# Other places for the transposes, memory rounds and router steps among the attention heads of a fused attention and expert kernel

**Trace summary.** How to read it: one execution, slowest core, us unless ns; L and a number is a source line. 1 busy time by engine, 2 the same in 40 slices (tenths; PEclk the granted TensorE clock), 3 DMA queues, 4 the chain that set the end, 5 groups by cost and what they waited for, 6 DMA issues and landing times.

```text
span 1968.4 us, 34932 instructions
## 1 busy us (share of the span) xinstructions
PE 1878.9 (95%) x9240; PEld 969.7 (49%) x9241; DVE 1031.4 (52%) x1989; ACT 983.5 (50%) x1919; POOL 923.7 (47%) x1131
## 2 busy tenths in 40 slices
PE   6799999999999999999999899999999999999995
PEld 5344445444544454445333454555555555555552
DVE  5677777887788777877887152122212221222111
ACT  3366776677667766776676532322332233233320
POOL 3532566676666656665644550333333333333342
PEclk9899999999999999999999999999999999999998
DMA  6423234533453335333442796777777777777779
GB/s 191 119 57 84 71 94 127 152 107 95 128 150 107 94 126 152 107 83 118 139 149 74 272 360 234 143 142 142 141 145 140 143 139 144 142 142 140 146 162 201
DMA packets 158486, 275.59 MB, mean 140 GB/s; under 512 B 28640, under 2 KB 64736, under 8 KB 155552
## 3 DMA queue, kind: packets, MB, share of 16 engines
q0 software_dynamic: 41392, 106.96, 26.9%
q1 hardware_dynamic: 108688, 147.61, 26.6%
q10 hardware_dynamic: 8288, 19.58, 2.9%
HBM read 143.55 MB, written 136.27 MB: 142 GB/s over the span
## 4 chain that ended last, share of the span: by engine, by line
PE 76%; DVE 11%; ACT 4%; DMA 3%; issue 3%; SPq 1%; POOL 1%; DVEq 0%; POOLq 0%
PE ps_gu L1886 22%; PE ps_pv L1194 10%; PE ps_exp L1181 8%; PE ps_max L1167 7%; PE ps_y L1905 7%; DVE mx L957 7%; PE ps_y L1909 4%; PE ps_x L1865 4%; PE ps_misc L1087 3%; ACT prob L707 2%; PE ps_misc L1136 1%; DMA out<-yt 1%; PE ps_misc L1101 1%; PE ps_misc L1075 1%; PE ps_misc L1058 1%
## 5 line engine op out<-in xcount | busy, mean ns | idle before, releaser
L957 DVE TENSOR_REDUCE mx<-ps_max 128x2 f32<-128x1024 f32 x512 | 617.8, 1220 | 175.8 <-PE ps_max L1167 161.5
L707 ACT ACTIVATE prob<-ps_exp 128x512 f32<-128x512 f32 x1024 | 584.8, 597 | 162.3 <-PE ps_exp L1181 142.7
L1181 PE MATMUL ps_exp<-qs,ks 98*128 98x512 bf16 x1024 | 392.8, 385 | 20.5 <-ACT prob L707 16.4
L1886 PE MATMUL ps_gu<-wts_sb,xT 128*128 x1152 | 402.7, 493 | 0.6 <-issue 0.4
L1582 POOL DMA_INDIRECT out<-yt,idx x72 | 112.4, 1560 | 471.6 <-ACT yt L1655 464.9
L1167 PE MATMUL ps_max<-ks,qs 96*128 96x512 bf16 x1024 | 310.6, 385 | 10.1 <-DVE mx L957 6.3
L1759 DVE COPY hT<-ps_h 128x384 f32<-128x384 f32 x88 | 49.1, 558 | 468.6 <-PE ps_h L1895 468.6
L1886 PEld LDWEIGHTS ps_gu<-wts_sb,xT 128*128 128x128 f32 x1152 | 207.6, 190 | 169.8 <-issue 55.6
L1194 PE MATMUL ps_pv<-prob,vs 128*32 128x512 f32 x2048 | 250.3, 607 | 0.0
L1645 ACT ACTIVATE gs<-ps_gu 128x192 f32<-128x192 f32 x176 | 58.1, 330 | 370.5 <-PE ps_gu L1886 370.4
L1181 PEld LDWEIGHTS ps_exp<-qs,ks 98*128 98x128 bf16 x1024 | 99.8, 98 | 200.5 <-ACT prob L707 86.5
(11 more groups left out here) (191 smaller groups left out, 2148.3 us busy)
## 6 DMA issues: line engine op xcount, KB each, us to landing
xt<-rows_by_expert SPq DMA_DIRECT2D x144, 264.5 KB, 2.8
dnr_sb<-in_dnr SPq DMA_DIRECT2D x144, 128.0 KB, 2.6
qk_parts<-parts POOLq DMA_DIRECT2D x112, 120.0 KB, 3.6
qs<-qk_parts SPq DMA_DIRECT2D x64, 192.0 KB, 3.0
wts_sb<-in_wts ACTq DMA_DIRECT2D x12, 1024.0 KB, 8.3
x_sb<-in_x SPq DMA_DIRECT2D x16, 512.0 KB, 4.6
qs<-qk_parts SPq DMA_DIRECT2D x64, 128.0 KB, 3.0
x_plus_memory<-am SPq DMA_DIRECT2D x16, 512.0 KB, 5.2
```

The costliest lines, as they stand in the source:

```text
L707: act.activation(prob[:, s, q], ps_exp[:, q % 2], ACT.Exp, scale=SCALE).then_inc(s_exp, 1)
L957: dve.tensor_reduce(mx[:, k % 2, 4 * s + 2 * p:4 * s + 2 * p + 2], ps_max[:, p], AX_X, ALU.max).then_inc(s_maxd, 1)
L1181: pe.matmul(ps_exp[:, q % 2], ks[0:ROWS + MROWS, kk, s * P:(s + 1) * P], qs[0:ROWS + MROWS, kk, q], start=True, stop=True).then_inc(s_sc, 1)
L1886: mm = pe.matmul(ps_gu[:, i, 0:2 * I], xT[:, i, d], w, start=(d == 0), stop=(d == DC - 1))
```

**Old kernel.**

| | us |
|---|---|
| median of 3 runs | 1972.29 (1971.21 to 1972.82) |
| the profiled execution, own time | 1970.33 |
| its span | 1968.4 |
| TensorE matmuls busy | 1878.9 (95%) |
| VectorE busy | 1031.4 (52%) |
| ScalarE busy | 983.5 (50%) |
| GpSimd busy | 923.7 (47%) |
| mean granted TensorE clock | 0.982 of full |

**Computes.**

```python
x = x + attn(layernorm(x))
x = x + ffn(layernorm(x))

# attn
q = x @ Wq.T; k = x @ Wk.T; v = x @ Wv.T
scores = einsum('bsqhd,bthd->bqhst', qh, kh) * scale
a_dot  = einsum('bqhst,bthd->bsqhd', softmax(scores), vh)
sigma_q = elu(q)
a_mem = sigma_q @ memory / (sigma_q @ memory_norm)
out = a_dot * (1 - w) + a_mem * w

# ffn
scores = sigmoid(x @ router_w.T)
_, topk_idx = top_k(scores + e_bias, 4)
topk_w = take_along_axis(scores, topk_idx) / sum
y_e = (silu(g) * u) @ d_w.T          # g, u = split(x @ gu_w.T), each expert e
out = sum_e combine[:, e] * y_e + shared(x)
```

**Change tried.** In the PV half of each head, a new call of the schedule stands between the two quarters (place minus a half). TensorE issues there: the two transposes of a unit's normed rows (from 12 and 11 places ahead of the unit's projections to 16 and 12 ahead; for unit 3, 12 and 8), the router unit's two transposes (place 4 and 8, now half a place sooner, for units before the last three), and the second and third memory rounds (from 28 and 30 to 24 and 28). ScalarE's and VectorE's copies move with them. For all but the last two units and one early one, the router's rank goes from place 17 to 21, the weights from 19 to 22, the slots from 23 to 25, the scatter from 24 to 26. ScalarE's copy of the head output moves from place 0 to place 1 of a head.

```diff
--- before.py
+++ after.py
@@ -258,18 +258,27 @@
     APART_C = 12
     SOONER = {"residual": -18, "stats": (-12, -10), "norm": -8, "T": (-4, -3), "logits": -2, "router": -1, "best": 0,
               "chosen": 1, "rank": 4, "weights": 5, "slots": 6, "scatter": 7}
-    USUAL = {"residual": -10, "stats": (-4, 0), "norm": 0, "T": (4, 8), "logits": 9, "router": 12, "best": 13,
-             "chosen": 14, "rank": 17, "weights": 19, "slots": 23, "scatter": 24}
+    LAST = {"residual": -10, "stats": (-4, 0), "norm": 0, "T": (4, 8), "logits": 9, "router": 12, "best": 13,
+            "chosen": 14, "rank": 17, "weights": 19, "slots": 23, "scatter": 24}
+    USUAL = LAST | {"rank": 21, "weights": 22, "slots": 25, "scatter": 26}
 
     def places_of(c):
 
-        if c == NU - 4:
-            return USUAL | {"scatter": 25}
         if c == NU - 1:
-            return USUAL | {"stats": (-4, -4)}
+            return LAST | {"stats": (-4, -4)}
+        if c == NU - 2:
+            return LAST
         return SOONER if c == NU - 3 else USUAL
 
-    MEMORY_OF_1 = {23: 8, 28: 9, 30: 10, 31: 11}
+    def places_of_T(a):
+
+        return (-12, -8) if a == 3 else (-16, -12)
+
+    def between_halves(place):
+
+        return place - 0.5
+
+    MEMORY_OF_1 = {23: 8, 23.5: 9, 24: 9, 27.5: 10, 28: 10, 31: 11}
     MEM_ROUNDS = [[(0, 0), (0, 1), (0, 2)], [(0, 3), (1, 0), (1, 1)], [(1, 2), (1, 3)]]
 
     def schedule(of_a, of_c, b):
@@ -674,7 +683,8 @@
                     act.wait_ge(s_amp, MEM * a)
                 act.activation(sig[:, 2 * j:2 * j + 2], qf[:, 2 * j:2 * j + 2], ACT.Relu).then_inc(s_rl, 1)
 
-            return {-12: [lambda: xnT_out(0)], -11: [lambda: xnT_out(1)], -3: [v_out], 1: [k_out], 7: [lambda: q_out(1)],
+            first, second = places_of_T(a)
+            return {first: [lambda: xnT_out(0)], second: [lambda: xnT_out(1)], -3: [v_out], 1: [k_out], 7: [lambda: q_out(1)],
                     7.5: [lambda: exp_q(1)], 8.5: [lambda: below(1)], 12: [lambda: relu_q(1)], 15: [lambda: q_out(0)],
                     15.5: [lambda: exp_q(0)], 16.5: [lambda: below(0)], 20: [lambda: relu_q(0)]}
 
@@ -728,7 +738,7 @@
                         if runs(g, 2, NG + 2):
                             exps(g, s, (2 * half_, 2 * half_ + 1))
                         at(8 * k + p - 0.5)
-                        if p == 0 and runs(g, 3, NG + 3):
+                        if p == 1 and runs(g, 3, NG + 3):
                             oT_out(g)
                         at(8 * k + p)
                         if p == 2 and runs(g, 1, NG + 1):
@@ -793,7 +803,7 @@
                 act.activation(v_all[:, 2 * a:2 * a + 2], BANK_OF_V[a][:, 0:UT].rearrange("p (t f) -> p t f", t=2), ACT.Copy,
                                scale=gate[:, 3:4]).then_inc(s_v, 1)
             unit2 = of_a(2)
-            for p in (-12, -11):
+            for p in places_of_T(2):
                 for task in unit2[p]:
                     task()
             split_done(4)
@@ -875,7 +885,7 @@
 
             later = 7 if a == 3 else 0
             return {-27 + later: [lambda: a_stats(0)], -26 + later: [lambda: a_stats(1)],
-                    23: [lambda: mem_out(0)], 28: [lambda: mem_out(1)], 30: [lambda: mem_out(2)]}
+                    23: [lambda: mem_out(0)], 24: [lambda: mem_out(1)], 28: [lambda: mem_out(2)]}
 
         def of_c(c):
 
@@ -1031,7 +1041,7 @@
             for a in range(2):
                 for chunk in range(2):
                     split(a, chunk)
-            for p in (23, 28, 30):
+            for p in (23, 24, 28):
                 for task in of_a(0)[p]:
                     task()
 
@@ -1114,10 +1124,11 @@
                 mm.then_inc(s_amp, 1)
                 set_free(s_am, MEM * a + n + 1)
 
-            return {-12: [lambda: a_T(0)], -11: [lambda: a_T(1)], -3: [a_v], -1: [lambda: a_k(0)], 1: [lambda: a_k(1)],
+            first, second = places_of_T(a)
+            return {between_halves(first): [lambda: a_T(0)], between_halves(second): [lambda: a_T(1)], -3: [a_v], -1: [lambda: a_k(0)], 1: [lambda: a_k(1)],
                     5: [lambda: a_q(1, 0)], 6: [lambda: a_q(1, 1)], 7: [lambda: a_q(1, 2)],
                     13: [lambda: a_q(0, 0)], 14: [lambda: a_q(0, 1)], 15: [lambda: a_q(0, 2)],
-                    23: [lambda: a_mem(0)], 28: [lambda: a_mem(1)], 30: [lambda: a_mem(2)]}
+                    23: [lambda: a_mem(0)], between_halves(24): [lambda: a_mem(1)], between_halves(28): [lambda: a_mem(2)]}
 
         def of_c(c):
 
@@ -1150,8 +1161,8 @@
                 set_free(s_misc, c + 2)
 
             at = places_of(c)
-            return {at["T"][0]: [lambda: c_T(0)], at["T"][1]: [lambda: c_T(1)], at["logits"]: [c_logits],
-                    at["rank"]: [c_rank]}
+            first, second = (between_halves(p) if c < NU - 3 else p for p in at["T"])
+            return {first: [lambda: c_T(0)], second: [lambda: c_T(1)], at["logits"]: [c_logits], at["rank"]: [c_rank]}
 
         def body(b):
             at = schedule(of_a, of_c, b)
@@ -1219,11 +1230,14 @@
                         if runs(g, 2, NG + 2):
                             scores(g, k, s, (2 * half_ + 1,))
                         if p == 0 and runs(g, 3, NG + 3):
-                            for t in (2, 3):
-                                pv(g - 1, (k + 1) % 4, t, 4 * g - 12 + t)
+                            pv(g - 1, (k + 1) % 4, 2, 4 * g - 10)
                         if p == 4 and runs(g, 2, NG + 2):
-                            for t in (0, 1):
-                                pv(g, (k + 2) % 4, t, 4 * g - 8 + t)
+                            pv(g, (k + 2) % 4, 0, 4 * g - 8)
+                        at(between_halves(8 * k + p))
+                        if p == 0 and runs(g, 3, NG + 3):
+                            pv(g - 1, (k + 1) % 4, 3, 4 * g - 9)
+                        if p == 4 and runs(g, 2, NG + 2):
+                            pv(g, (k + 2) % 4, 1, 4 * g - 7)
                         at(8 * k + p)
                         if p == 2 and runs(g, 1, NG + 1):
                             max_T(g, k)
@@ -1271,7 +1285,7 @@
                 mm.then_inc(s_proj, 1)
             set_free(s_xnT, 1)
             pe.wait_ge(s_cst, 6)
-            for a, at in ((2, (-12, -11)), (0, (23, 28, 30)), (2, (-3, -1))):
+            for a, at in ((2, [between_halves(p) for p in places_of_T(2)]), (0, (23, 23.5, 27.5)), (2, (-3, -1))):
                 for p in at:
                     for task in of_a(a)[p]:
                         task()
```

**Estimate beforehand.** TensorE was taken as the bound in attention. Waits saved, 0.42 + 0.36 + about half of 0.65, or 1.1 us a block, times 14 give 15 us; part comes back, 9 net: 1963 us, range 1952 to 1973.

**After the run.** Run time went up by 1.5%.

The kernel with the change takes 2002.64 us (median of 8 runs, 2000.88 to 2006.1) beside 1972.7 us: a ratio of 1.0153, 95% interval 1.014 to 1.0165. It is slower by 30 us.

A forecast was written before the change was run, and what follows sets the result against it.

The forecast's parts named there:

- That TensorE sets the pace of the attention blocks: Attention stage: TensorE busy 234.28 of 240 us, VectorE 190.91; idle time to win 1.55 us a block, gain capped near 22 us.
- That two named waits go: Maxima's transpose behind rank counts (0.42 us a block) and keys behind last memory round (0.36): both waits go whole.
- That a PV quarter is cover enough and costs nothing to cut off: PV halves: a quarter as cover and four places between a unit's transposes remove most of the exponentials' delay; no split cost counted.
- the pace of VectorE at the emptied places: Places 17 to 19 and 21 to 27 keep less TensorE work; VectorE's maxima set the pace, 15 us becomes 9 net.
- That the exponentials come sooner: Scores behind late exponentials: about half of TensorE's 0.65 us wait a block goes, as one unit's transposes are no longer adjacent.
- The strongest way to the other side: Router's transposes half a place sooner wait 0.5 us a block for GpSimd's norms, with late maxima: about 1976 us.

**Why the prediction was wrong.**

The forecast was 1963 us, a gain of 9; the kernel took 2002.6, a loss of 30. The main cause is the splitting of the PV halves, where a half is the run of 16 matmuls of probabilities by V, cut in two quarters with another job between. With the same places but no half split, the kernel took 1983.7 us, 0.4% above the kernel before instead of 1.5%, and a block of four heads, which had grown from 65.28 to 67.72 us, was back at 65.88 (blocks at full clock). That is 1.84 of the 2.44 us. About half of it is a wait of 1.0 us at the second memory round, where one quarter was too short a cover, and the rest is the splitting itself. The later copy of the head output on ScalarE gives the remaining 0.7 us: with that undone as well a block took 65.19 us and the kernel 1973.4 us, level with the kernel before (ratio 0.9994, 0.9977 to 1.001).

**That TensorE sets the pace of the attention blocks: right.** The loss stands in full in the time between its starts: ten blocks of full load grew by 2.3 us each, the loop by 31.0 us, the whole kernel by 31.3.

**That two named waits go: right, and worth nothing net.** The waits behind the rank counts (3.8 us in the 600 us looked at) and at the keys behind the last memory round (3.2 us) are gone. Place 31, the keys, fell from 2.32 to 1.74 us. But the second memory round moved from five places behind the first round to one place behind it, with that place's scores and a single PV quarter between, and there TensorE waited 9.1 us in the same stretch, 1.0 a block, for VectorE to read the first round out. The new wait alone is larger than the two that went. With both moved rounds behind the whole half instead of between the quarters, that wait was 0.4 us and the kernel 11.5 us faster. The trace points to a second parent of the wait, the router's weights, which the change put in front of VectorE's read (place 22 instead of 19). In the two early blocks that have no router work TensorE did not wait at all for the same round between the same quarters. Which of the two moves is the better one to undo, no run shows.

**That a PV quarter is cover enough and costs nothing to cut off: the step that failed.** The forecast counted the quarter as cover for the job next to it and had no term at all for the split. The cover failed at the second memory round, as said. The split isn't free either: a half takes 1.85 us unsplit, and 1.00 + 1.00 us split, and four transposes between the quarters take 0.58 us where behind a whole half they take 0.49. Together that is 0.23 us at each split, six times a block. A place with transposes lasts 3.54 us with the half split and 3.31 unsplit. With the four transposes of a block put behind whole halves the kernel gained 5 us, and a block 0.63 us instead of 4 times 0.23, since later places gave part back. The Trainium skill, "TensorEngine Tiling (Array Packing)", section "Key Properties", says that a change of the tiling mode drains TensorE. The trace agrees in direction: PV runs on tiles of 32 columns, the transposes and memory rounds on the whole array, and each split adds one passage from one to the other and back. A memory round of six matmuls takes 0.67 us to the next start between two scores, 0.77 behind a whole half, and 0.87 between two quarters, so each border with PV costs it 0.1 us. No run tells the drain from the weight loads that lie at the same borders.

There is a second side to it. A job between scores is partly free, and a job at a PV half is not. At a place with scores alone, TensorE's four matmuls take 0.87 us, but the place lasts 1.08 to 1.3, as VectorE needs 1.22 us for its maxima and ScalarE 1.2 for its exponentials. When a memory round and a unit's second transposes left such places, those shrank by little: place 30 from 1.32 to 1.21 us without a round of 0.44 us, place 21 from 1.34 to 1.08 without transposes of 0.47 us (the rank counts came in their place). At the PV half there is no such slack, and place 16 grew from 2.82 to 3.31 us by the same transposes unsplit, their full time. The forecast had the pace of VectorE at the emptied places as a loss of 6 us, 0.4 a block. It named that mechanism but put it too small: at their new places the moved jobs cost 1.5 us a block (places 16 and 24, unsplit). VectorE and ScalarE also stand longer during the longer pause in scores. VectorE's wait for them went from 80.2 to 110.3 us, and ScalarE's for scores or for the half's output from 115.9 (80.8 + 35.1) to 143.2. Whether that costs time of its own isn't shown.

**That the exponentials come sooner: wrong.** TensorE's wait for them was to shrink by half; it went from 6.0 to 13.0 us in the same 600 us, and with no half split it was 17.1. The forecast overlooked a one-line part of the change, ScalarE's copy of the head output at place 1 instead of 0 of each head. At place 0 it falls at the end of the pause that a PV half makes, when ScalarE has nothing else to do. The timeline of the kernel before shows that, with ScalarE idle for 1.29 us until the half is done and the first exponential of the next scores only 0.49 us behind the copy:

```profile
556.33 0.60 ACT L713 ACTIVATE oT<-ps_pv 128x512 f32<-128x512 f32 x1 [1.29 <-PE ps_pv L1194]
...
556.82 2.32 ACT L707 ACTIVATE prob<-ps_exp 128x512 f32<-128x512 f32 x4
```

At place 1 it lies among the exponentials, once a block directly behind another 0.62 us activation, and TensorE stood 0.94 us there. Undone on the unsplit kernel that was worth 10 us, 0.69 a block, and TensorE's wait for the exponentials fell from 17.1 to 8.8 us. Undone on the split kernel it gained nothing. Blocks at full clock took 67.95 us against 67.72, because there the head's copy waits for the second quarter and holds up the copy of the transposes behind it, which shows as a new wait of 0.3 us a block at the logits. That kernel took 15 us more, but about 14 of them go with a lower granted clock (0.977 against 0.984), whose cause is open. So the copy's loss is in part a cost of where the transposes stand: as long as they sit inside the halves, neither place is good.

**The strongest way to the other side that was named did not happen.** The router's transposes half a place sooner were to wait 0.5 us a block for GpSimd's norm. In the first 1,060 us of the trace after, TensorE waited 1.7 us for GpSimd's norms in all. Only the first of the two norms is ever near: in the kernel before, both are done by 580.9 us, and TensorE takes the first at 579.9 and the second at 589.4. The time came out beyond that rival's 1976 us, for other reasons.

**The router's later places.** Alone on the kernel before they cost 1.3 us a block, because place 21 also held a transpose there and it waited that long behind the rank counts (1992.3 us, ratio 1.0116, part of it by a lower granted clock in two of the four executions). Inside the change that clash doesn't exist, but the weights at place 22 stand in front of VectorE's read of the first memory round. With the splits and the later copy undone, the new places of all jobs together gained nothing: they win 0.17 us a block at place 18, 0.39 at 22, 0.19 at 25, 0.22 at 28 and 0.57 at 31, and lose 0.49 at place 16 and 1.0 at 24.

What stays open: how the 4.0 us of the first block, where three units overlap, divide (about 2 go with the clock; only the steady blocks were taken apart), what the router's weights at their old place would save, and what made the clock fall in the split kernel with the copy put back.

**What to carry to other kernels.**

Before moving a job to "cover" a wait, ask of both places whether TensorE is the pace there. At a place where another engine is slower, a small job is partly free; inside a long run of TensorE work it costs all of its time. Don't break a run of matmuls in narrow column tiles with full-array work unless the wait that goes is larger than the cost of the extra passage there and back, here 0.23 us. When jobs share one PSUM bank, count for each move the reader that must finish between it and its new neighbour, ahead of that reader whatever stands in the engine's queue; and cost the one-line moves of small copies on the other engines as closely as the big ones. Before explaining 10 us in 2,000, compare the granted clocks, or stretches of the traces in which it was the same.

**What the runs showed of the hardware.**

- One passage more between 32-column tiles and the full array and back: 0.15 us on the PV quarters (1.85 against 2.00) and about 0.1 us on the four transposes between them (0.49 against 0.58) or on a memory round of six matmuls (0.77 against 0.87).
- The share of busy TensorE hid the loss: 95% in both kernels, with busy PV time up by 16 us for the same 2048 matmuls. The distances between starts told the difference.
- The same kernel's time follows the granted clock: the router's move alone took 1982.7 us at 0.984 and 2001.3 us at 0.974.
